# Relative-position attention: one of sixteen table tiles replaced by six rows of the score product

**Profile.** The page is one execution under the profiler, slowest core; times in us unless marked ns, Lnnn a source line. Parts: engine busy times, 40 slices in busy tenths (PEclk is TensorE's granted clock), DMA queues, the critical chain, the costliest instruction groups (busy, mean ns, idle before and its releaser), DMA issues. The chain is left out here.

```text
span 2885.2 us, 53492 instructions
## 1 busy us (share of the span) xinstructions
PE 2521.4 (87%) x19084; PEld 1753.8 (61%) x19084; DVE 2055.5 (71%) x5771; ACT 1627.6 (56%) x2069; POOL 1883.5 (65%) x1535
## 2 busy tenths in 40 slices
PE   3988688788878888599999999999999499999998
PEld 1655477677767777366666666666666355555553
DVE  4767277667767777577777777777777388888885
ACT  1645556566556666277878778788877222222222
POOL 2333356565765564488888888888888356666664
PEclk7999777778778778599999999999999799999999
DMA  3688799999999999999999999999998312222210
GB/s 117 226 296 269 259 401 386 378 400 385 398 393 387 376 404 388 316 328 317 302 313 308 312 310 306 304 306 301 314 301 266 132 68 77 77 77 77 77 48 24
DMA packets 301960, 773.59 MB, mean 268 GB/s; under 512 B 37608, under 2 KB 104496, under 8 KB 258048
## 3 DMA queue, kind: packets, MB, share of 16 engines
q1 hardware_dynamic: 277152, 660.82, 66.6%
q10 hardware_dynamic: 17888, 86.27, 9.2%
q0 software_dynamic: 6656, 23.07, 2.3%
HBM read 417.39 MB, written 352.63 MB: 267 GB/s over the span
## 5 line engine op out<-in xcount | busy, mean ns | idle before, releaser
L952 POOL TENSOR_SCALAR t_neg<-t_neg,t_low 128x512 f32<-128x512 f32 x512 | 793.6, 1563 | 121.5 <-DVE t_low L1153 117.2
L1153 DVE CUSTOM_DVE_ANT_1 t_neg<-t_ps,t_r 128x512 f32<-128x512 f32 x1024 | 667.6, 686 | 250.5 <-issue 245.5
L1215 ACT ACTIVATE t_eT<-t_pt 128x1024 f32<-128x1024 f32 x512 | 524.3, 1024 | 211.6 <-PE t_pt L1072 211.0
L1072 PE MATMUL t_pt<-t_ident,t_neg 128*128 128x128 f32 x4096 | 617.3, 273 | 4.7 <-POOL t_neg L952 4.2
L1072 PEld LDWEIGHTS t_pt<-t_ident,t_neg 128*128 128x128 f32 x4096 | 516.4, 142 | 82.9 <-POOL t_neg L952 5.9
L1537 PE MATMUL e_pX<-e_we,e_h2T 128*128 128x512 f32 x1024 | 455.8, 596 | 14.3 <-DVE e_even L1745 14.3
L1060 PE MATMUL t_ps<-t_kb,t_qa 96*128 96x512 bf16 x1024 | 399.1, 390 | 62.0 <-DVE t_low L1153 37.2
L831 DVE TENSOR_TENSOR d_r<-d_pq,d_r 128x1024 f32<-128x1024 f32 x256 | 299.6, 1219 | 139.0 <-ACT d_r L804 103.8
L1205 ACT ACTIVATE t_neg<-t_neg,t_low 128x512 f32<-128x512 f32 x512 | 369.2, 721 | 46.3 <-DVE t_low L1153 46.3
L831 DVE TENSOR_TENSOR ad_nat<-d_pq,ad_nat 128x1024 f32<-128x1024 f32 x256 | 298.6, 1218 | 121.0 <-ACT ad_nat L804 99.5
L706 POOL COPY ad_nat<-ad_nat 32x2048 f32<-32x2048 f32 (+1 forms) x156 | 294.3, 1886 | 104.6 <-DMA ad_nat<-q_by_place_scratch 98.3
(11 more groups left out here) (156 smaller groups left out, 3269.6 us busy)
## 6 DMA issues: line engine op xcount, KB each, us to landing
t_r<-r_scratch SPq DMA_DIRECT2D x1024, 256.0 KB, 6.5
r_scratch<-d_r SPq DMA_DIRECT2D x128, 1024.0 KB, 9.3
r_scratch<-ad_nat SPq DMA_DIRECT2D x128, 1024.0 KB, 7.0
ad_nat<-q_by_place_scratch ACTq DMA_DIRECT2D x78, 256.0 KB, 6.3
q_rows_scratch<-a_part SPq DMA_DIRECT2D x16, 768.0 KB, 4.7
k_rows_scratch<-a_part SPq DMA_DIRECT2D x16, 768.0 KB, 6.7
q_by_place_scratch<-ad_nat SPq DMA_DIRECT2D x6, 2048.0 KB, 16.8
k_by_place_scratch<-ad_nat SPq DMA_DIRECT2D x6, 2048.0 KB, 19.4
```

What stands on the lines that cost most here:

```text
L952: nc.gpsimd.tensor_scalar(neg[:, j % RING, t, :], neg[:, j % RING, t, :], low[:, j % RING, t:t + 1], None, ALU.subtract).then_inc(pool_sub, 1)
L1072: last = nc.tensor.transpose(p_t[t // 2][:, t % 2, c, :], neg[:, j % RING, t, c * P:(c + 1) * P], ident[:])
L1153: nc.vector.tensor_tensor_reduce(out=neg[:, j % RING, t, :].rearrange("p (c r) -> p c r", r=TB), in0=p_s[t % 2][:].rearrange("p (c r) -> p ...
L1215: nc.scalar.activation(to, p_t[half][:], ACT.Exp, scale=(1.0 if half else -1.0)).then_inc(exped, 1)
```

**Timings so far.**

| | before |
|---|---|
| time, median of 3 runs | 2890.61 us (2886.45 to 2895.83) |
| the profiled execution | 2886.97 us, span 2885.2 us |
| PE busy | 2521.4 us (87%) |
| DVE busy | 2055.5 us (71%) |
| ACT busy | 1627.6 us (56%) |
| POOL busy | 1883.5 us (65%) |
| DMA moved | 773.59 MB, mean 268 GB/s |

**Reference program.**

```python
pos_l = jnp.arange(S)[:, None]
pos_r = jnp.arange(S)[None, :]
dist_idx = pos_l - pos_r + M - 1              # S = 512, M = 256
pos_emb = dist_emb[dist_idx]                  # dist_emb has 2*M - 1 = 511 rows
rel_q = jnp.einsum('bhld,lrd->bhlr', q, pos_emb)
rel_k = jnp.einsum('bhrd,lrd->bhlr', k, pos_emb)
scores = (jnp.einsum('bhqd,bhkd->bhqk', q, k) + rel_q + rel_k) / sqrt(16)
probs = softmax(scores)
ctx = jnp.einsum('bhqk,bhkd->bhqd', probs, v)
```

**Modification.** The tile (rc, lc) = (0, 3) of each group is no longer computed. Zeros are stored at its place in the table by the projections, one 1 MB store a batch. The vectors that stand for it, one number per l and one per r and head, are taken from neighbouring tiles in the distances stage, split in three bf16 parts each, and stored; the attention loads them as rows 96 to 101 of q and k, against ones on the other side, and zeros outside the tile's columns. The table's reads keep their shape.

```diff
 def projections(...):
+        zero = sb("a_zero", [P, TB * TB // GB])
...
+                def store_zero(b):
+                    g, part_of = divmod(b, GB)
+                    at = (NT - 1) * TB * TB + part_of * (TB * TB // GB)
+                    sp.wait_ge(zeroed, 1)
+                    sp.dma_start(r_d[g][0, :, at:at + TB * TB // GB], zero[:]).then_inc(zero_stored, 16)
...
                     store_rows(b, 0)
                     if b == nb - 1:
                         store_rows(b, 1)
+                    store_zero(b)
                     if b == GB - 1:
                         store_nat(0, 0)
                     if b == EARLY:
                         load_early()

+                sp.wait_ge(zero_stored, 16 * nb)
...
                 nc.gpsimd.memset(ident[:], 0.0).then_inc(ident_zero, 1)
+                nc.gpsimd.memset(zero[:], 0.0).then_inc(zeroed, 1)
...
 def distances(...):
+        tiles = [tile for tile in tiles if tile[1:] != (0, NT - 1)]
...
-        new_k = [i % NT == 0 for i in range(NTILE)]
+        new_k = [i == 0 or tiles[i][:2] != tiles[i - 1][:2] for i in range(NTILE)]
...
             def _(dve):
-                for i in range(NTILE):
+                def split_edge(g):
+
+                    NE_STEP = NU + 1 + 3
+                    done = NE_STEP * g + NU + 1
+                    dve.wait_ge(edge_step, done)
+                    later(dve, edge_stored, 16 * g)
+                    nc.vector.tensor_copy(by_row[:, 0::9, :], edge[:]).then_inc(edge_step, 1)
+                    dve.wait_ge(edge_step, done + 1)
+                    nc.vector.tensor_tensor(edge_rest[:], edge[:], by_row[:, 0::9, :], ALU.subtract).then_inc(edge_step, 1)
+                    dve.wait_ge(edge_step, done + 2)
+                    nc.vector.tensor_copy(by_row[:, 1::9, :], edge_rest[:]).then_inc(edge_step, 1)
+                    dve.wait_ge(edge_step, done + 3)
+                    nc.vector.tensor_tensor(by_row[:, 2::9, :], edge_rest[:], by_row[:, 1::9, :], ALU.subtract
+                                            ).then_inc(edge_done, 1)
+
+                nc.vector.memset(edge_rows[:], 1.0)
+                for i, (g, rc, lc) in enumerate(tiles):
                     dve.wait_ge(k_out, NU * (i + 1))
                     for n in range(NU):
+                        part = r[i % 2][:, n * QL:(n + 1) * QL, :]
+                        if (rc, lc) == (0, NT - 2):
+                            if n == 0:
+
+                                later(dve, edge_done, g)
+                                nc.vector.tensor_copy(edge[:, 1, :], r[i % 2][:, TB - 1, :]).then_inc(edge_step, 1)
+                            if n == NU - 1:
+                                dve.wait_ge(edge_step, (NU + 4) * g + 1)
                         dve.wait_ge(q_units, NU * i + n + 1)
-                        part = r[i % 2][:, n * QL:(n + 1) * QL, :]
+                        if (rc, lc) == (1, NT - 1):
+
+                            nc.vector.tensor_copy(edge[:, 0, n * QL:(n + 1) * QL], pq[n % 2][:, :, 0]).then_inc(edge_step, 1)
                         nc.vector.tensor_tensor(part, pq[n % 2][:], part, ALU.add).then_inc(q_added, 1)
+                    if (rc, lc) == (1, NT - 1):
+                        split_edge(g)
...
                 for i, (g, rc, lc) in enumerate(tiles):
+                    if (rc, lc) == (1, NT - 2):
+                        sp.wait_ge(edge_done, g + 1)
+                        sp.dma_start(edge_d[g], edge_rows[:]).then_inc(edge_stored, 16)
...
 def attention(...):
-        qa = sb("t_qa", [ROWS, 1, SLOTS, S], BF16)
-        kb = sb("t_kb", [ROWS, 1, SLOTS, S], BF16)
+        qa = sb("t_qa", [ROWS + EDGE, 1, SLOTS, S], BF16)
+        kb = sb("t_kb", [ROWS + EDGE, 1, SLOTS, S], BF16)
...
-        BATCH = 16 * (len(T_Q_LOADED) + len(T_K_LOADED))
+        BATCH = 16 * (len(T_Q_LOADED) + len(T_K_LOADED) + 2)
+        Q_EDGE, K_EDGE = slice(S - TB, S), slice(0, TB)
...
+                for u in range(2):
+                    nc.gpsimd.memset(kb[ROWS:ROWS + EDGE, 0, u * H:(u + 1) * H, TB:S].bitcast(F32), 0.0).then_inc(k_zeroed, 1)
+                pool.wait_ge(k_zeroed, 2)
...
+                for u in range(2):
+                    nc.vector.memset(qa[ROWS:ROWS + EDGE, 0, u * H:(u + 1) * H, 0:S - TB].bitcast(F32), 0.0).then_inc(q_zeroed, 1)
...
+                def load_edge(b, half, x):
+                    tensor, columns = ((qa, Q_EDGE), (kb, K_EDGE))[x]
+                    first = H // 2 * half
+                    n = b % GB * H + first
+                    at = b % 2 * H + first
+                    act.dma_start(tensor[ROWS:ROWS + EDGE, 0, at:at + H // 2, columns],
+                                  edge_d[b // GB, n:n + H // 2, x].rearrange("n r l -> r n l")).then_inc(batch_loaded[half], 16)
...
                                 load(b + 1, at // len(pieces), at % len(pieces))
+                                if at % len(pieces) < 2:
+                                    load_edge(b + 1, at // len(pieces), at % len(pieces))
```

More of the change, by code:

```diff
@@ L45 @@
 SD = 3 * D
+EDGE = 6
 LOADS = 16 * len(LOADED)
@@ L224, in inverse_root, with projections @@
     then(nc.vector.tensor_tensor(y, y, t, ALU.mult))
-def projections(nc, ins, mod_d, tab_d, h_d, n_d, rows_d, v_d, nat, n_stored, early, nb=NB):
+def projections(nc, ins, mod_d, tab_d, h_d, n_d, rows_d, v_d, r_d, nat, n_stored, early, nb=NB):
     tab, k_early, tab_loaded, k_loaded, k_copied = early
@@ L269, in projections @@
         h_stored = [sem(f"a_h_stored{u}") for u in range(2)]
+        zeroed = sem("a_zeroed")
+        zero_stored = sem("a_zero_stored")
         w_loaded = sem("a_w_loaded")
@@ L643, in _, with distances @@
                 empty_parts(nb - 1, 1)
-def distances(nc, n_d, r_d, nat, n_stored, early, ng=NG):
+def distances(nc, n_d, r_d, edge_d, nat, n_stored, early, ng=NG):
     tab, k_early, tab_loaded, k_loaded, k_copied = early
@@ L676, in distances @@
              flat[:, NQ * BLOCK:NQ * BLOCK + 2 * TB * TB].bitcast(F32).rearrange("n (l r) -> n l r", r=TB)]
+        edge = sb("d_edge", [P, 2, TB])
+        edge_rest = sb("d_edge_rest", [P, 2, TB])
+        edge_rows = sb("d_edge_rows", [P, 2, EDGE, TB], BF16)
+        by_row = edge_rows[:].rearrange("n x r l -> n (x r) l")
         pq = [ctx.enter_context(nc.psum_tensor(f"d_pq{u}", [P, QL, TB], F32)) for u in range(2)]
@@ L685, in distances @@
         q_added = sem("d_q_added")
+        edge_step = sem("d_edge_step")
+        edge_done = sem("d_edge_done")
+        edge_stored = sem("d_edge_stored")
         r_stored = [sem(f"d_r_stored{u}") for u in range(2)]
         tiles = [(g, rc, lc if rc % 2 == 0 else NT - 1 - lc) for g in range(ng) for rc in range(NT) for lc in range(NT)]
+        tiles = [tile for tile in tiles if tile[1:] != (0, NT - 1)]
         NTILE = len(tiles)
         new_q = [i == 0 or (tiles[i][0], tiles[i][2]) != (tiles[i - 1][0], tiles[i - 1][2]) for i in range(NTILE)]
-        new_k = [i % NT == 0 for i in range(NTILE)]
+        new_k = [i == 0 or tiles[i][:2] != tiles[i - 1][:2] for i in range(NTILE)]
         q_turn = [sum(new_q[:i + 1]) for i in range(NTILE)]
@@ L853, in _, with attention @@
                     sp.wait_ge(r_stored[u], 16 * NP * NTILE // 2)
-def attention(nc, rows_d, v_d, r_d, cT_d, nb=NB):
+                sp.wait_ge(edge_stored, 16 * NG)
+def attention(nc, rows_d, v_d, r_d, edge_d, cT_d, nb=NB):
     ctx = ExitStack()
@@ L903, in attention @@
         batch_loaded = [sem(f"t_batch_loaded{i}") for i in range(2)]
-        BATCH = 16 * (len(T_Q_LOADED) + len(T_K_LOADED))
+        BATCH = 16 * (len(T_Q_LOADED) + len(T_K_LOADED) + 2)
+        Q_EDGE, K_EDGE = slice(S - TB, S), slice(0, TB)
+        q_zeroed = sem("t_q_zeroed")
+        k_zeroed = sem("t_k_zeroed")
         K_PLACES, Q_FIRST = (10, 12, 15, 18), 10
@@ L1123, in head @@
                             widen(G)
+                pe.wait_ge(q_zeroed, 2)
+                pe.wait_ge(k_zeroed, 2)
                 pe.wait_ge(q_copied, 2)
@@ L1260, in _ @@
                         load(0, half, piece)
+                    for x in range(2):
+                        load_edge(0, half, x)
                 batch(0)
@@ L1786, in program @@
     r_d = [scratch(f"r{g}_scratch", [NT, P, RPITCH]) for g in range(NG)]
+    edge_d = scratch("edge_scratch", [NG, P, 2, EDGE, TB], BF16)
     modulation(nc, ins, mod_d, tab_d)
@@ L1800, in program @@
         early = tab, k_early, tab_loaded, k_loaded, k_copied
-        projections(nc, ins, mod_d, tab_d, h_d, n_d, rows_d, v_d, nat, n_stored, early)
-        distances(nc, n_d, r_d, nat, n_stored, early)
-    attention(nc, rows_d, v_d, r_d, cT_d)
+        projections(nc, ins, mod_d, tab_d, h_d, n_d, rows_d, v_d, r_d, nat, n_stored, early)
+        distances(nc, n_d, r_d, edge_d, nat, n_stored, early)
+    attention(nc, rows_d, v_d, r_d, edge_d, cT_d)
     experts(nc, ins, mod_d, h_d, cT_d, out)
```

**After the run.** New time over old: 0.9974, so close to no change.

| | before | after |
|---|---|---|
| time, median of 17 runs | 2889.25 us (2886.02 to 2895.83) | 2880.59 us (2873.03 to 2890.84) |
| ratio, with its 95% interval | | 0.9974 (0.9967 to 0.9982) |
| the profiled execution, its span | 2886.97 us, 2885.2 us | 2887.47 us, 2885.7 us |
| table stage, first to last addition | 819.3 us, 32 tiles | 777.1 us, 30 tiles |
| attention, first to last table addition | 1043.0 us | 1075.0 us |

The kernel became 0.26% faster, 8.7 us, where 38.6 were forecast. The profiled execution of the changed kernel is one of its longer ones; it is 0.5 us longer in span than that of the kernel before, so in this pair what the table stage saves is given back elsewhere in full.

The account below looks back on a forecast made before the run. The prediction took the table stage to be bound by its transfers and the attention to be paced by PE. Its sum was 2890.6 - 51 + 7 + 3 + 2 = 2852 us, range 2834 to 2876.

Parts of the forecast that it names:

- edge loads priced by the time of their issue: Attention: 60 edge loads cost ScalarE's queue about 0.43 us each, 26 us beside an engine busy 80%; perhaps 2 us come through.
- the attention was paced by PE: Attention: PE is busy 677 of 700 us and sets the pace.
- A tile takes its transfers along: Table stage: a tile left out takes its transfers along; two tiles at 25.6 us each, 51 us less.
- the stage is bound by its transfers: Table stage: bound by transfers, with a DMA share of 1.01 at 401 GB/s, PE busy 85 of 100 us, DVE 71.
- The vector work on the edges: Table stage: some twenty small extra operations in two tiles, 3 us at most.
- The zeros in the projections: Projections: 16 stores of 1 MB, 42 us of all engines, mostly fit into 58 us idle; 7 us come through.
- The 102 rows: Attention: a score matmul streams the same 512 columns with 102 rows in place of 96, so nothing is added.
- the memsets: Attention's start: 6 us of memsets end before the first copy at 1199.56 can start, so they add nothing.
- The strongest way to the other side: Zeros hide nowhere (42 us) and 1,024 score matmuls pay 30 ns each (31 us): 2913 us; chance of slower 0.04.

**Why the prediction was wrong.**

The forecast was 2852 us, 38.6 less than before, and an outcome within 0.3% was given a chance of 0.06; measured were 2880.6, 8.7 less, which is 0.26%. The direction held, the size did not.

**The step that failed: edge loads priced by the time of their issue, beside an attention that PE paces.** The six rows that stand for the left-out tile are loaded by 12 KB loads, four a batch. The prediction gave the 60 of them in the stream 2 us, from 26 us of issue time on ScalarE's queue, and nothing for their effect on the table's loads. The main cause of the small gain is these loads: they delay the table's loads. Without those of batches 2 to 15 the changed kernel took 2858.4 us, 22.2 us less, and its attention 1043.1 us from first to last addition of the table, where the changed kernel took 1075.0 and the kernel before 1043.0. Put into a kernel that still computes all 32 tiles, they made it 25.7 us slower than before (2917.5 against 2891.7 us). In the changed kernel VectorE waited 31 times, 62.0 us in all, for a head's table, and each wait ended 0.11 to 0.14 us after the last write with which that head's loads report that they are complete; 29 of these waits are behind the first batch, where the kernel before has none.

It is not their bandwidth: 12 KB a load is 0.8 MB in all, and the queue they use shows a share of 9.6% of the engines' time, where before had 9.2%. It is not their issue either, 0.35 us each: with the same 48 packets of each load in sixteen spare rows, issued as often, the kernel took 2862.7 us in the median, with them in six spare rows 2880.7. It is how much falls on few engines. The target has six rows, and the trace has six closing packets for each of these loads where the others have sixteen. With eight packets on each of sixteen rows, as many as each of the six rows gets, the kernel took 2872.9 us. Each of the four loads of a head's table is closed by sixteen writes to a semaphore, and the table is complete when the last of these 64 has come. In the changed kernel the 60th came 6.5 us after the last issue, before 6.6; the 64th came at 12.3, before at 7.9. The last four writes, one for each of the four loads, point to one engine of the sixteen that falls behind; the trace does not name it.

That the attention was paced by PE was read rightly: every batch after the first took 65.2 us before (one 65.5). What was missed is that the transfers could become the limit. The windows had a sign of it, a DMA share of 1.03 through the whole attention, in a stage that needs 309 GB/s to keep this pace. PE busy 677 of 700 us tells which engine sets the pace, and nothing of how much room the transfers have. The share alone doesn't tell it either: it was 1.03 in both kernels. The room was there before, a head's table was complete 3.7 us or more ahead of its first addition, 11.1 us in the mean; in the changed kernel 3.8 us were left in the mean, and none at 29 heads, all between the ninth and the fourteenth of a batch counted from 0, after the loads of the next batch had run beside those of the table in heads 0 to 11.

**A tile takes its transfers along: half wrong.** The prediction took the mean of 25.6 us a tile, 51 us for two. The stage lost 42.2 us. The tile at the corner needs q rows that the next tile needs as well and k rows that the three before it need, so it takes no reads along; only its stores fall away. The queue of the reads carried 50.35 MB in the table stage before and 50.47 MB after, the queue of the stores 268.79 and 253.06 MB. All packets, then the two queues' packets, MB and share, between the stage's first and last addition, of before and then of after:

```profile
DMA packets 49185, 320.34 MB, mean 392 GB/s; under 512 B 8185, under 2 KB 10430, under 8 KB 10430
...
q1 hardware_dynamic: 38863, 268.79, 81.9%
q10 hardware_dynamic: 10240, 50.35, 16.2%
```

```profile
DMA packets 47863, 304.66 MB, mean 392 GB/s; under 512 B 7976, under 2 KB 10949, under 8 KB 11205
...
q1 hardware_dynamic: 37508, 253.06, 81.2%
q10 hardware_dynamic: 10278, 50.47, 17.2%
```

Two tiles' stores of 8.39 MB each, less 0.8 MB for the edges stored in their place, are 16.0 MB, where the queue shows 15.7 less; at the 392 GB/s of the whole stage, before and after, 16.0 MB are 40.8 us, and 42.2 were measured. That the stage is bound by its transfers was right; the tile should have been priced by the bytes that go with it, not by the mean.

**The vector work on the edges: too cheap, and without effect.** Forecast were some twenty operations and 3 us at most. They are 42 operations and 16.0 us of VectorE, but VectorE has idle time in this stage, and the bytes alone account for the 42.2 us but for 1.4.

**The zeros in the projections: right in kind.** Forecast were 7 us of 42 coming through; the table stage's first addition came 3.9 us later, and the DMA share there rose from 0.80 to 0.97.

**The 102 rows: right.** They were given nothing, and with them, but without the edge loads, the attention took the 1043.1 us of before. The score products last 391 ns in the mean, before 390, and there are 1,024 of each.

**The attention's start: the memsets cost nothing, as forecast,** but 4.3 us were added all the same, from the table's last addition to the attention's first (29.0 us for 24.7). The first copies wait for edge loads, which stand in line with those of the first batch. Every other run with edge loads keeps these first ones, and the same gap is 26.1 to 28.8 us in them, so what they cost is not settled.

**The strongest way to the other side** supposed zeros that hide nowhere and a price on the six rows, and ended at 2913 us; with the forecast's 5 us for vector work and edge loads, which its sum leaves out, it is 2918. Neither supposition came true; the loss was in a third place.

With the terms as measured in the profiled pair, 3.9 - 42.2 + 4.3 + 32.0 + 2.5 = +0.5 us; the cause of the last 2.5 us, after the attention's last addition, stays open. Over 17 runs each the gain is 8.7 us, as the changed kernel's runs spread over 17.8 us and the profiled one was among its longer. The kernel before spreads over 9.8. That would fit a stage that loses more in some executions than in others, but only one execution of each was traced.

**What to carry to other kernels.**

A stage paced by one engine can have a second limit close by. When an engine is busy all the time and the DMA share is near 1 as well, ask of every load added there on which DMA engines it falls. The room of the transfers is read from how long before its use each buffer was complete; here it was 11.1 us in the mean before and 3.8 after. A small load over few partitions need not be cheap: here loads of 12 KB over six rows closed with six writes in place of sixteen and cost 22 us. With the same packets spread over sixteen rows, 18 of the 22 were gone in the median; loading them where the queues are not full is the other way, which no run here shows. In a stage that is bound by its transfers, a part of the work that is left out saves the bytes that nobody else needs, not the mean.

**What the runs showed of the hardware.**

An edge load of 12 KB over six rows closed with six packets, over sixteen rows with sixteen (54 and 64 packets a load). Four such loads a batch, 192 packets of 28 ns, are 5.4 us of packet time, 0.9 us on each engine if six share it, and they cost a batch of 65.2 us between 0 and 5.5 us. Over the 15 batches that load edges for the next one that is 13 us on each engine against 32.0 us lost in the profiled pair. The delay is larger than the time that the packets took; the runs don't show what multiplies it.

Beside them the 2 KB packets of the table's loads grew from 105.8 to 108.9 ns in the mean (between 1300 and 2000 us). The delay of these loads shows in their last four closing writes of 64 (the 61st at 9.4 us after the last issue, before at 6.8), hardly in the sixty before.

A DMA share of 1.03 stood beside loads that were complete 3.7 us or more before their use, and beside loads that were waited for.

Memsets of 6 rows x 3,072 elements took 2.6 us each on VectorE as on GpSimd, 0.85 ns an element of a row; GpSimd's of 128 rows x 1,024 took 0.95 us, 0.93 ns an element of a row. For each element of a row, six rows cost nearly as much as 128.
